# Position stage of an attention and mixture-of-experts kernel: weights normalised after the value products, turned one step behind the scores

## The edit

In the position stage the softmax's weights are no longer divided by their sums before the value products. The values get four more columns that mark the heads, so that the product of weights and values, now with the weights as the stationary side and 68 moving columns, gives the sums beside the outputs; VectorE takes the reciprocals and scales the output (`ao`). Sixteen products with the identity turn that output (`turn`), one step later than the projection's input was ready before, and ScalarE copies it once for both groups. The four sums on VectorE and GpSimd's division go. The residual is added by GpSimd from its own load (`x1`) instead of by TensorE. The keys and values are spread into head blocks by eight small DMAs a step (the blocks beside the heads are written once, for the first two steps). ScalarE's copies of the transposed weights go ahead of the exponentials, and it copies queries and values for both groups at once. Row normalisation (`shift`, `logits`, `rows`) moves to the step after. SyncE waits for the routing plan and fetches the first expert block four of its steps later, which is after the store of step 28 instead of step 26. In the first stage a sum of two residuals on VectorE is left out, as its two parts are now used apart.

```diff
-        total12 = [whole[0][:, :, 0:D], pz[1][:].rearrange("p (c n) -> p c n", c=TC)]
...
+                if has(k - 1):
+                    for u in places:
+                        after(sp, dve_did["x1"], k - 1, u)
+                        sp.dma_start(dst[seq(k - 1, u)][:, :, 0:D], x12[u][:, :, 0:D]).then_inc(stored1[u], 16)
...
-                        after(sp, dve_did["sum"], k - 1, u)
-                        sp.dma_start(dst[seq(k - 1, u)][:, :, 0:D], total12[u]).then_inc(stored1[u], 16)
...
-                        v.tensor_tensor(total12[u], x12[u][:, :, 0:D], x12[u][:, :, D:2 * D], ALU.add
-                                        ).then_inc(dve_did["sum"], 1)
...
-        qg = brief("qg", [KV1, TG, JQ, S])
-        last12 = brief("kvd", [P, D + WIDE])
-        kvd = [a[:, 0:TG * NKV * S].rearrange("p (t g s) -> p t g s", t=TG, g=NKV) for a in last12]
-        rows12 = lambda j, u: last12[u][:] if j == LAST else x12[u][:]
+        pass_by = lambda name, shape: passing.enter_context(nc.sbuf_tensor(name, shape, F32))
+        qg = pass_by("qg", [KV1, U2, TG, JQ * S])
+        kvd = [pass_by(f"kvd{n}", [P, U2, NKV * TG * S]) for n in range(2)]
         pw = [brief(f"pw{n}_", [P, TG * NKV, S]) for n in range(2)]
         pwT = brief("pwT", [P, TG, JQ, S])
-        vb = [brief(f"vb{n}_", [P, TG, P]) for n in range(2)]
+        VN = KV1 + NKV
+        vb = [pass_by(f"vb{n}", [P, U2, TG, VN]) for n in range(2)]
+        ao = pass_by("ao", [P, U2, TG * KV1])
...
-            with sp.Fori(0, EARLY_STORES) as j:
-                for u in places:
-                    after(sp, pe_did["res"], j, u)
-                    load(j + 1, u)
-                for u in places:
-                    store(j, u)
...
+            def key_heads(j):
+                after(sp, pe_did["score"], j - 2, U2 - 1)
+                after(sp, pe_did["vT"], j - 2, U2 - 1)
+                for g in range(NKV):
+                    rows = slice(g * HD, (g + 1) * HD)
+                    sp.dma_start(kvd[j % 2][rows, :, g * TG * S:(g + 1) * TG * S],
+                                 pr.pairs[rows, j, U2 * DC * P:].rearrange("p (u n) -> p u n", u=U2)
+                                 ).then_inc(kv_in[j % 2], 16)
+                    rows = slice(KV1 + g * HD, KV1 + (g + 1) * HD)
+                    sp.dma_start(kvd[j % 2][rows].rearrange("p u n -> p (u n)").rearrange("p (m n) -> p m n", n=P)
+                                 [:, :, g * S:(g + 1) * S], pr.kv[rows, j]).then_inc(kv_in[j % 2], 16)
+
+            def step(k):
+                if k + 2 <= LAST:
+                    key_heads(k + 2)
+                if k >= 2:
+                    after(sp, dve_did["h1"], k - 2, U2 - 1)
+                    if k - 1 <= LAST:
+                        load(k - 1, x2, slice(D, D + WIDE), x2_in)
+                    after(sp, pool_did["res"], k - 2, U2 - 1)
+                    if k - 1 <= LAST:
+                        load(k - 1, x1, slice(0, D), x1_in)
+                    store(k - 2)
...
+            for k in range(EARLY_STORES + 4):
+                step(k)
             sp.wait_ge(pr.planned, 1)
             sp.wait_ge(pr.scattered[0], 16 * K * EARLY_GROUPS)
-            def step(j):
-                for u in places:
-                    after(sp, pe_did["res"], j, u)
-                    if j + 1 < LAST:
-                        load(j + 1, u)
-                for u in places:
-                    store(j, u)
-
-            step(EARLY_STORES)
             pr.fetch_x(sp, 0)
-            step(EARLY_STORES + 1)
             pr.fetch_w(sp, 0, "moe_w1", pr.w1[0], pr.w1_in[0])
-            step(EARLY_STORES + 2)
-            for u in places:
-                load_last(u)
+            step(EARLY_STORES + 4)
+            step(EARLY_STORES + 5)
             pr.fetch_x(sp, 1)
-            step(EARLY_STORES + 3)
             pr.fetch_w(sp, 0, "moe_w2", pr.w2, pr.w2_in)
             pr.fetch_w(sp, 1, "moe_w1", pr.w1[1], pr.w1_in[1])
-            for u in places:
-                store(LAST, u)
+            step(EARLY_STORES + 6)
...
                 if has(k - 2):
+                    if k > 2:
+                        pool.wait_ge(stored, 16 * (k - 2))
+                    after(pool, dve_did["h1"], k - 2, U2 - 1)
+                    pool.wait_ge(x1_in, 16 * (k - 1))
+                    g.tensor_tensor(res[:], h1[:, :, 0:D], x1[:], ALU.add).then_inc(pool_did["res"], 2)
                     after(pool, dve_did["mv"], k - 2, U2 - 1)
                     g.tensor_scalar(spread[:], mv[:, :, 1], LN_EPS, None, ALU.add).then_inc(pool_did["spread"], 2)
                     after(pool, pool_did["spread"], k - 2, U2 - 1)
                     after(pool, act_did["nrm"], k - 3, U2 - 1)
                     g.tensor_tensor(rstd[:], spread[:], half[:], ALU.pow).then_inc(pool_did["rstd"], 2)
-                if has(k):
-                    for u in places:
-                        after(pool, dve_did["rden"], k, u)
-                        g.tensor_tensor(pw[k % 2][u][:], pw[k % 2][u][:], den[:, u, :].unsqueeze(2)
-                                        .broadcast_to([P, TG * NKV, S]), ALU.mult).then_inc(pool_did["soft"], 1)
...
                 if has(k):
+                    keys = kvd[k % 2]
                     for u in places:
                         after(pe, dve_did["sub"], k - 1, u)
                         t_.matmul(ps_s[u][:], pr.queryb[:].rearrange("p j s -> p (j s)"),
                                   pr.causalb[0:KV1].rearrange("p t g s -> p (t g s)"),
                                   start=True, stop=False, skip_group_check=True)
-                        after(pe, act_did["q"], k, u)
-                        after(pe, dve_did["kv"], k, u)
-                        after(pe, act_did["v"], k - 1, u)
+                        if u == 0:
+                            after(pe, act_did["q"], k, U2 - 1)
+                            after(pe, act_did["v"], k - 1, U2 - 1)
+                            if k >= 2:
+                                pe.wait_ge(kv_in[k % 2], 16 * 2 * NKV * (k // 2))
+                        if k < 2:
+                            after(pe, dve_did["kv"], k, u)
+                            after(pe, pool_did["kv"], k, u)
                         for t in range(TG):
-                            score = t_.matmul(ps_s[u][:, t * P:(t + 1) * P], qg[u][:, t].rearrange("p j s -> p (j s)"),
-                                              kvd[u][0:KV1, t].rearrange("p g s -> p (g s)"),
+                            score = t_.matmul(ps_s[u][:, t * P:(t + 1) * P],
+                                              qg[:, u, t],
+                                              keys[0:KV1, u].rearrange("p (g t s) -> p g t s", g=NKV, t=TG)[:, :, t],
                                               start=False, stop=True, skip_group_check=True)
-                            turned_v = t_.transpose(ps_v[u][:, t * KV1:(t + 1) * KV1],
-                                                    kvd[u][KV1:P, t].rearrange("p g s -> p (g s)"),
+                            turned_v = t_.transpose(ps_v[0][:, (u * TG + t) * KV1:(u * TG + t + 1) * KV1],
+                                                    keys[KV1:P, u, t * P:(t + 1) * P],
                                                     pr.cst[KV1:P, C_ID + KV1:C_ID + P])
                         score.then_inc(pe_did["score"], 1)
                         turned_v.then_inc(pe_did["vT"], 1)
                 if has(k - 2):
-                    for u in places:
-                        after(pe, act_did["ao"], k - 2, u)
-                        after(pe, act_did["res"], k - 3, u)
-                        for h in range(2):
-                            ins = t_.matmul(ps_h[u][:, 0:WIDE], aoT[u][:, h].rearrange("p t s -> p (t s)"),
-                                            pr.wproj[:, h, :], start=(h == 0), stop=(h == 1), skip_group_check=True)
-                        ins.then_inc(pe_did["h"], 1)
+                    after(pe, act_did["ao"], k - 3, U2 - 1)
+                    for u in places:
+                        after(pe, dve_did["norm"], k - 2, u)
+                        for t in range(TG):
+                            for jp in range(2):
+                                rows = slice(jp * KV1, (jp + 1) * KV1)
+                                ins = t_.matmul(ps_v[1][rows].rearrange("p (u h t s) -> p u t h s", u=U2, h=2, t=TG)[:, u, t],
+                                                ao[rows, u, t * KV1:(t + 1) * KV1],
+                                                pr.cst[rows, C_ID + jp * KV1:C_ID + (jp + 1) * KV1]
+                                                .rearrange("p (h s) -> p h s", h=2), start=True, stop=True)
+                        ins.then_inc(pe_did["turn"], 1)
                 if has(k - 1):
                     for u in places:
-                        after(pe, pool_did["soft"], k - 1, u)
-                        after(pe, act_did["ao"], k - 2, u)
+                        after(pe, act_did["exp"], k - 1, u)
```

(198 more changed lines are left out.)

85 lines of the change are left out of this document (39 added, 46 removed).

## What the kernel has to compute

```python
x = x + attn(cond(x, cond_1024))                 # within each sequence
x = x + ffn(cond2(x, cond_1024))
# in ffn, hidden_states S=32, B=256, H=256; 16 query heads on 4 key heads of 16
ln1 = _layer_norm(hidden_states, ln1_weight, ln1_bias)
qkv = jnp.einsum('sbh,oh->sbo', ln1, qkv_weight)
...
scores = jnp.einsum('bgqsd,bgtd->bgqst', qb, kb) * scale
scores = jnp.where(causal, scores, jnp.finfo(scores.dtype).min)
attn = jax.nn.softmax(scores, axis=-1)
ao = jnp.einsum('bgqst,bgtd->bgqsd', attn, vb)
...
h1 = hidden_states + jnp.einsum('sbh,oh->sbo', ao, proj_weight)
ln2 = _layer_norm(h1, ln2_weight, ln2_bias)
probs = jax.nn.softmax(ln2.reshape(-1, H) @ router_weight, axis=-1)
# the two best experts of each row, up to the capacity: gelu(rows @ w1[e]) @ w2[e],
# weighted and added to h1
```

## Baseline

| | |
|---|---|
| time, median of 3 runs | 1145.7 us (1145.56 to 1149.06) |
| time of the profiled execution | 1142.12 us |
| its span | 1140.3 us |
| TensorE busy | 1077.0 us, 94% |
| VectorE busy | 911.6 us, 80% |
| ScalarE busy | 808.0 us, 71% |
| GpSimd busy | 548.9 us, 48% |

### One profiled run, no edit

The page is one execution under the profiler, slowest core; times in us unless marked ns, Lnnn a source line. Parts: engine busy times, 40 slices in busy tenths (PEclk is TensorE's granted clock), DMA queues, the critical chain, the costliest instruction groups (busy, mean ns, idle before and its releaser), DMA issues. The chain is left out here.

```text
span 1140.3 us, 25100 instructions
## 1 busy us (share of the span) xinstructions
PE 1077.0 (94%) x8056; PEld 993.9 (87%) x8056; DVE 911.6 (80%) x2299; ACT 808.0 (71%) x1834; POOL 548.9 (48%) x504
## 2 busy tenths in 40 slices
PE   7899999999999889999998998799999999999995
PEld 7699999999999778778887877699989999999995
DVE  5577877877876589999999988997767877777872
ACT  2367777777776579888888888667667777777751
POOL 0022212212212223477887766588865644555756
PEclk8899999999999899999999999899999999999998
DMA  8333534533521213344545476678787868776764
GB/s 305 127 98 98 161 115 116 165 114 115 155 79 66 74 44 103 105 148 147 163 154 148 149 219 209 156 193 221 164 212 184 197 184 204 195 197 173 185 131 54
DMA packets 119770, 171.81 MB, mean 151 GB/s; under 512 B 15036, under 2 KB 90716, under 8 KB 119644
## 3 DMA queue, kind: packets, MB, share of 16 engines
q1 hardware_dynamic: 93052, 136.00, 37.6%
q0 software_dynamic: 26592, 34.24, 16.5%
HBM read 104.04 MB, written 67.97 MB: 151 GB/s over the span
## 5 line engine op out<-in xcount | busy, mean ns | idle before, releaser
L1499 POOL DMA_INDIRECT out_rows<-y,row x142 | 238.5, 1680 | 154.0 <-DVE y L2153 61.9
L183 PE MATMUL gh<-w2h,hh 128*128 128x256 f32 x568 | 160.7, 283 | 2.6 <-issue 2.6
L185 PE MATMUL gh<-w2h,hl 128*128 128x256 f32 x568 | 160.8, 283 | 0.0
L184 PE MATMUL gh<-w2l,hh 128*128 128x256 f32 x568 | 160.7, 283 | 0.0
L1693 ACT ACTIVATE xh<-gs,ln 128x512 fp32r<-128x512 f32 (+1 forms) x78 | 53.4, 736 | 112.5 <-PE gs L191 112.5
L1469 POOL DMA_INDIRECT slot_rows<-kept,slot x104 | 107.0, 1029 | 28.8 <-issue 28.2
L183 PEld LDWEIGHTS gh<-w2h,hh 128*128 128x128 f32 x568 | 108.9, 192 | 3.9 <-issue 2.8
L184 PEld LDWEIGHTS gh<-w2l,hh 128*128 128x128 f32 x568 | 108.9, 192 | 1.2
L185 PEld LDWEIGHTS gh<-w2h,hl 128*128 128x128 f32 x568 | 108.9, 192 | 0.0
L974 POOL TENSOR_TENSOR layer_low<-whole,layer_high 128x528 fp32r<-128x528 f32 x32 | 41.7, 1324 | 121.1 <-ACT layer_high L892 121.1
L978 POOL TENSOR_SCALAR spread<-mv 128x2 f32<-128x2 f32 x32 | 7.0, 217 | 187.1 <-DVE mv L1143 185.8
(11 more groups left out here) (391 smaller groups left out, 3878.4 us busy)
## 6 DMA issues: line engine op xcount, KB each, us to landing
w1e<-in_moe_w SPq DMA_DIRECT2D x39, 512.0 KB, 5.8
w2e<-in_moe_w SPq DMA_DIRECT2D x39, 512.0 KB, 3.9
xr<-slot_rows SPq DMA_DIRECT2D x32, 532.0 KB, 5.7
xg<-x_rows SPq DMA_DIRECT2D x62, 260.0 KB
x_rows<-x SPq DMA_DIRECT2D x32, 264.0 KB, 2.8
xT<-in_xT SPq DMA_DIRECT2D x32, 256.0 KB, 2.7
x<-in_x SPq DMA_DIRECT2D x32, 256.0 KB, 3.1
out_rows<-res SPq DMA_DIRECT2D x64, 128.0 KB, 2.5
```

The source lines that it names most:

```text
L183: nc.tensor.matmul(out, at_a(ah), at_b(bh), start=first, stop=False, skip_group_check=True)
L184: nc.tensor.matmul(out, at_a(ah), at_b(bl), start=False, stop=False, skip_group_check=True)
L185: return nc.tensor.matmul(out, at_a(al), at_b(bh), start=False, stop=last, skip_group_check=True)
L1499: g.indirect_dma_start(out=out, out_offset=bass.IndirectOffsetOnAxis(ap=row[m % NR][:, t:t + 1], axis=0), in_=y[m % 2][:, t, :], in_offset ...
```

## Timing with the edit

Faster: a run takes 1.1% less time than it did.

The changed kernel takes 1133.04 us (median of 4 runs, 1130.58 to 1133.85) against 1145.63 us of the kernel before in the same comparison: a ratio of 0.9893, interval 0.987 to 0.9916, so 10 to 15 us less. The profiled execution took 1133.85 us (span 1132.1), that of the kernel before 1142.12 us (span 1140.3); the two traces thus show 8.2 us of it.

| | before | after | difference of the stretch |
|---|---|---|---|
| first scores of the position stage | 397.46 | 394.91 | -2.55 |
| scores of the last step | 664.59 | 648.31 | -13.73 (267.13 to 253.40 us for 31 steps) |
| first product of expert block 0 | 687.30 | 678.47 | +7.45 (22.71 to 30.16 us of drain) |
| first product of expert block 1 | 696.22 | 687.73 | +0.34 |
| end of the span | 1140.3 | 1132.1 | +0.29 |

A forecast was written before the change was run, and what follows sets the result against it. TensorE's order with the copies it waits for was taken to bound the position step: 8.6 - 0.73 - 0.75 + 1.1 - 0.1 = 8.1 us. 31 steps times 0.5 us save 15.5 us: 1130 us, range 1114 to 1147.

The forecast's parts named there:

- Residual products: TensorE, position stage: the products adding the residual go, saving 0.73 us a step.
- The wait for the weights' copy: TensorE, ahead of the value products: this 0.75 us a step should be covered by the output projection running in the gap.
- The turning products: TensorE: 16 small products turning the normalised output, 32 half-width loads, add 0.9 to 1.9 us a step, likeliest 1.1.
- The value products: TensorE: 68 columns moved instead of 128 but still 16 full weight loads, so only 0.1 us less a step.
- no longer binds: VectorE, position stage: loses two head spreads and two sums, gains two half-width products; nearly 2 us less, so not the limit.
- The loop through ScalarE: Position stage: scores, turn, transposes and ScalarE's copies and exponentials before the next scores take some 8 us, capping the gain.
- should pass them on: Expert stage behind the position stage: bound by TensorE, it should pass on the 15.5 us gained.
- bad case: Turning products serial at 1.9 us, ScalarE loop equally longer, first expert block a few us late: 8.8 us a step, about 1152 us.
- 31 steps times 0.5 us: Position stage: the gain of 0.5 us a step over 31 steps makes 15.5 us.

## Looking back

### Why the prediction was right about the time, and where it missed a step

**The main cause.** TensorE no longer waits for the copy of the weights ahead of its value products. In the 28 position steps behind the first three its idle time fell from 17.3 to 2.0 us and its busy time only from 228.0 to 225.6, so they took 227.6 us in place of 245.2: the products with the identity for the residual went (0.96 us in a plain step, one without routing work in it), but about as much came in with those that turn the output (1.08). Two things ended the wait. The output projection now runs in it, and VectorE was relieved (184.0 us busy in these steps, from 237.0). Plain steps fell from 8.32 to 7.93 us, which makes 10.9 of the 17.7 us. The steps with VectorE's routing work in them, where TensorE had waited up to 1.38 us, fell from 8.5 to 9.5 us to 7.9 to 9.0; that they are lengthened less makes the other 6.7.

Three runs show what the gain needs, each of the changed kernel with one thing put back. With the residual's products back on TensorE it took 1156.3 us, slower than the kernel before. With the projection behind the value products the wait came back, 28.7 us in 31 steps, and it took 1213.2 us, in part for other reasons: of the 84.8 us by which these steps grew, 39.3 were idle time of TensorE and 45.5 the same products at a lower granted clock (0.86, from 0.98). With three idle sums on VectorE, which give back 43 of the 53 us that the change took from it in those 28 steps, it took 1153.4 us, and these steps 14.0 us more. With two such sums it took 1135.1 us: so VectorE has some 1.3 us a step to spare now, but not 2, at that place of its order. That the division on GpSimd is gone and that ScalarE copies the weights ahead of the exponentials was not tried alone.

**The terms of the sum.** The prediction reckoned a step of 8.6 us down to 8.1: residual products away, the wait for the weights' copy covered, the turning products added, a little off the value products. The trace has 8.62 us before and 8.17 after, in the mean of the 31 steps. In a plain step, by the starts of the products: residual products -0.96 us, turning products +1.08, transposes with the wait behind them -0.34, projection -0.11, value products -0.06, in all -0.39.
- Residual products, said to be worth 0.73 us, the time of their weight loads: 0.96 us, and put back they cost 0.92. Undersized.
- The wait for the weights' copy, said to be 0.75 us: that is how long the weight loads stood idle, 22.2 us in all between 400 and 648 us. The products themselves waited 15.8 us, about 0.55 us a step and 0.24 in a plain one, and 0.3 us in all after the change. The wait did end as forecast; the term was oversized, as it was read from the row of the loads.
- The turning products, estimated at 0.9 to 1.9 us and likeliest 1.1: the trace has 1.08 us from their first load to the next group's. Their 32 loads of half width took 1.01 us where 16 of full width took 1.86.
- The value products, given 0.1 us less for 68 columns in place of 128: 0.06 us less in a plain step (1.89 to 1.83 us from their start to the next group's). The Trainium skill states in "TensorE: Matmul & The Clock Gate", section "LDWEIGHTS (loading the stationary operand)", that the time of a weight load goes by the columns of the weights. This trace agrees: with 128 columns in the weights on both sides, the row of 16 loads took 1.86 us before and 1.98 after.

**VectorE "no longer binds".** Right for the step as it is (147.7 us busy of 180, from 175.4). The change took two sums and two head spreads a step from it (two, and not four sums: the trace before has 42 of them in these 180 us, some 21 steps). But the prediction gave VectorE's relief no place in its sum, though VectorE was the fullest engine in the stretch that it read, and the run with three idle sums shows that without most of this relief the new TensorE order makes the kernel no faster.

**The loop through ScalarE.** Said to close at some 8 us. In one step its two query copies start at 467.60, take 1.25 us and so end at 468.85, and the next scores start at 468.97, so it is near; but between 400 and 648 us TensorE waited for the queries only twice, 1.6 us in all, both times in the first three steps. TensorE's own order is the limit, with the loop close behind.

**The step that failed: the expert stage "should pass them on".** It didn't take over all that the position stage gave. The last scores start 16.3 us earlier, the end comes 8.2 us earlier in the two traces. The drain behind the last scores, up to the first expert product, grew from 22.7 to 30.2 us. The prediction had the later fetch in its bad case only, at "a few us", and no term for the longer pipeline. Three things lie in it. The first expert weights come late for a ScalarE that is now ahead, by 2.53 us. VectorE makes the low parts of the first block's weights behind the last projection instead of ahead of it. And each of the last two outputs has one more stage to go through (reciprocal, scaling, turn, copy), with TensorE idle between: its granted clock was 0.87 in the mean of 648 to 688 us against 0.95 in the drain before (664.6 to 696.2), and the last projection, right behind waits of 0.72 and 2.04 us, took 3.64 us instead of 2.05, at a granted clock of 0.56, near the lower of the clock's two levels (1.2 of 2.4 GHz). With the fetch alone one step earlier, the second block came 1.3 us earlier behind the last scores; with the low parts ahead of the last projection as well, 3.2 us earlier, but only 2.1 us of 8.1 reached the end. The second block then still starts 4.6 us later behind the last scores than in the kernel before (36.2 against 31.6 us). The rest is put down to the extra stage and the clock from the trace; no run took that stage away.

**The start, which no term had.** "31 steps times 0.5 us" takes all steps alike. The first three took 25.8 us in place of 21.9. TensorE was idle for 3.3 us in them, from 4.0, but busy for 22.5 us, from 17.9, and its granted clock was 0.67 to 0.90 where it had been 1.00. In the six runs made from the changed kernel they took 23.0 to 26.6 us. Why the clock was lower there, no run shows.

**Why 1130 was still close to 1133.** In part by luck. The 28 steps behind the first three gave 17.7 us, more than the 14 that 0.5 us a step makes of them; the first three took 3.9 back, so the steps gave 13.7 us where 15.5 were forecast. The first scores came 2.6 us earlier, which no term had (a sum on VectorE and a later store are gone in the first stage; no run isolates it), and the drain took 8.1 back. The traces' difference of 8.2 us lies below that of the medians, 12.6: the trace before is of a run faster than its four timed ones (1143.49 to 1149.06), that after of the slowest of its four (1130.58 to 1133.85).

**The other side.** The prediction's bad case was added up too low. The turning products at 1.9 us in place of 1.1 make a step of 8.9 us, not 8.8, and some 10 us more than before in 31 steps, about 1156 us instead of 1152, with nothing yet for the loop or the later fetch. They took 1.08 us, so this case did not come about.

### What to carry to other kernels

When two engines are both nearly full in a stage, look for what to take from each; an idle copy of the removed work, put back on one engine at a time, tells which of the two is needed. Put independent work of the same engine into the wait for a copy, but look at what hangs on the moved work: the same projection one place later cost 80 us, about half of it through the granted clock. A step added to a software pipeline is paid at its end, so what the next stage needs first should be fetched and prepared by the new, earlier time, and a gain in the middle should be forecast with the hand-overs ahead of it and behind it. And price a wait by the idle time of the products in all steps, not by the row of the loads in one.

### What was not expected of the hardware

Matrix products whose weights change each time hardly got faster when their moving columns went from 128 to 68: a group with 16 weight loads went from 1.89 to 1.83 us. And in the run with the projection behind the value products, where TensorE waited 1 to 2 us in a step and never longer than 1.63 at once, the granted clock was 0.85 in the mean of 180 us instead of 1.00, and a projection that takes 2.05 us took up to 3.83.
